# Two layer normalisations of each attention turn, moved from VectorE to ScalarE

## The edit

The eight subtract-and-multiply operations of each normalisation (VectorE) become eight ScalarE activations with a scale per partition (the inverse root) and a bias per partition (minus mean times inverse root, one new small VectorE operation for all 8 tiles). VectorE's wait for the second normalisation's output buffer moves ahead of the write of H.

```diff
+            nb, b_nb = pb("nb", [P, GT], 2), [sem(f"b_nb{e}") for e in range(2)]
...
+                    def norm(e, y, z, done):
+                        s.wait_ge(b_nb[e], 1).then_inc(b_nb[e], -1)
+                        for r in range(GT):
+                            last = nc.scalar.activation(z[:, r, :], y(r), ACT.Identity, scale=rs[e][:, r:r + 1], bias=nb[e][:, r:r + 1])
+                        last.then_inc(done, 1)
...
                         if "f" in parts:
+                            norm(0, lambda r: Xg[:, r, bass.ds(t + 1, 1), :].rearrange("p o d -> p (o d)"), z1, b_z1)
                             s.wait_ge(b_T1, 1).then_inc(b_T1, -1)
...
                         if "o" in parts:
+                            norm(1, lambda r: H[:, r, :], z2, b_z2)
                             s.wait_ge(b_T2, 1).then_inc(b_T2, -1)
...
+                    def shift(e):
+                        v.wait_ge(ln_sems["power"], 1).then_inc(ln_sems["power"], -1)
+                        nc.vector.scalar_tensor_tensor(out=nb[e][:], in0=mv[e][:, :, 0], scalar=-1.0, in1=rs[e][:],
+                                                       op0=ALU.mult, op1=ALU.mult).then_inc(b_nb[e], 1)
...
                         if "f" in parts:
-                            normalise(v, x1, mv[0], rs[0], lambda r: z1[:, r, :]).then_inc(b_z1, 1)
+                            shift(0)
                         if "o" in parts:
                             v.wait_ge(b_o, 1).then_inc(b_o, -1)
                             v.wait_ge(b_hfree, 1).then_inc(b_hfree, -1)
+                            v.wait_ge(b_z2free, 1).then_inc(b_z2free, -1)
...
                         if "o" in parts:
-                            v.wait_ge(b_z2free, 1).then_inc(b_z2free, -1)
-                            normalise(v, lambda r: H[:, r, :], mv[1], rs[1], lambda r: z2[:, r, :]).then_inc(b_z2, 1)
+                            shift(1)
```

## The program it belongs to

```python
def _layernorm(x, w, b):
    mu = jnp.mean(x, axis=-1, keepdims=True)
    var = jnp.mean((x - mu) ** 2, axis=-1, keepdims=True)
    return (x - mu) * jax.lax.rsqrt(var + EPS) * w + b
ln1 = _layernorm(hidden_states, ln1_weight, ln1_bias)
qkv = jnp.einsum('sbh,oh->sbo', ln1, qkv_weight)
...
scores = jnp.where(causal, jnp.einsum('qbhd,kbhd->bhqk', q, k) * scale, -1e30)
attn = jax.nn.softmax(scores, axis=-1)
attn_out = jnp.einsum('bhqk,kbhd->qbhd', attn, v).reshape(S_, B_, H_)
hidden_after_attn = hidden_states + jnp.einsum('sbh,oh->sbo', attn_out, proj_weight)
ln2 = _layernorm(hidden_after_attn, ln2_weight, ln2_bias).reshape(-1, H_)
logits = ln2 @ router_weight.T
probs = jax.nn.softmax(logits, axis=-1)
```

## The kernel as it stood

| | |
|---|---|
| median of the timed runs | 3365.02 us |
| span of the profiled execution | 3366.4 us |
| attention, from its first to its last VectorE operation | about 210 to 621 us of the span |
| DVE busy between 400 and 500 us | 88.33 us |
| ACT busy in the same 100 us | 17.52 us |
| POOL busy in the same 100 us | 60.00 us |
| PE busy in the same 100 us, granted clock | 43.66 us, 0.57 |
| plain ScalarE copy of 128x1024 out of PSUM (L398) | 1.01 us |
| second normalisation in the last three turns | 2.65, 5.64 and 4.03 us |

### Profiler output for the unedited kernel

How to read it: one execution, slowest core, us unless ns; L and a number is a source line. 1 busy time by engine, 2 the same in 40 slices (tenths; PEclk the granted TensorE clock), 3 DMA queues, 4 the chain that set the end, 5 groups by cost and what they waited for, 6 DMA issues and landing times. The chain is left out here.

```text
span 3366.4 us, 23947 instructions
## 1 busy us (share of the span) xinstructions
PE 1672.5 (50%) x5960; PEld 948.8 (28%) x5960; DVE 2449.8 (73%) x2543; ACT 1065.2 (32%) x1173; POOL 1928.4 (57%) x902
## 2 busy tenths in 40 slices
PE   7643443200990042314655655655656655655477
PEld 6543443100770010102222223223223222222233
DVE  4658888500113438998998998988998998998961
ACT  1111211000440023423543543533543543543422
POOL 1127556176007715786676676676676677677740
PEclk8866655555995565656877877877877877877789
DMA  1400000011442210000000000000000000000000
GB/s 49 185 0 1 0 0 0 4 49 37 155 140 62 71 40 13 0 0 0 0 10 7 4 10 7 4 10 7 3 10 6 3 10 7 4 4 7 4 7 7
DMA packets 41193, 78.60 MB, mean 23 GB/s; under 512 B 6273, under 2 KB 22841, under 8 KB 40960
## 3 DMA queue, kind: packets, MB, share of 16 engines
q1 hardware_dynamic: 32896, 61.59, 5.3%
q0 software_dynamic: 8192, 15.89, 1.7%
HBM read 40.61 MB, written 37.75 MB: 23 GB/s over the span
## 5 line engine op out<-in xcount | busy, mean ns | idle before, releaser
L1303 POOL TENSOR_TENSOR m_ch<-m_h,m_Cs 128x1024 f32<-128x1024 f32 x128 | 504.9, 3944 | 572.1 <-POOLq L1302 287.6
L1143 DVE TENSOR_TENSOR_SCAN m_h<-m_dA,m_dBx 128x1024 f32<-128x1024 f32 x256 | 727.5, 2882 | 25.2 <-DVEq L1140 25.2
L1331 PE MATMUL ps<-m_bc,m_sel 96*128 96x512 bf16 x512 | 189.0, 508 | 667.6 <-PEq L1444 610.4
L1306 POOL TENSOR_TENSOR m_ch<-m_h,m_Cs 128x1024 f32<-128x1024 f32 x128 | 385.1, 3009 | 0.0
L1003 ACT COPY m_Cs<-ps 128x1024 f32<-128x1024 f32 x128 | 129.3, 1010 | 609.6 <-ACTq L1002 609.6
L1124 DVE TENSOR_TENSOR m_dBx<-ps,m_dx 128x1024 f32<-128x1024 f32 x256 | 299.4, 1211 | 22.3 <-DVEq L1122 22.3
L1010 ACT ACTIVATE m_dA<-m_delta,m_rate 128x1024 f32<-128x1024 f32 x256 | 275.6, 1138 | 40.6 <-ACTq L1008 39.7
L1331 PEld LDWEIGHTS ps<-m_bc,m_sel 96*128 96x128 bf16 x512 | 50.6, 112 | 809.5 <-issue 794.9
L1314 POOL TENSOR_TENSOR m_acc<-m_acc,m_ch 128x1024 f32<-128x1024 f32 x88 | 252.1, 2865 | 38.8 <-POOLq L1281 27.1
L1420 PE MATMUL ps<-m_ha,wf 128*128 128x512 f32 x512 | 249.5, 642 | 4.7 <-PEq L1337 2.9
L1420 PE MATMUL ps<-m_hb,wf 128*128 128x512 f32 x512 | 247.5, 638 | 2.1 <-PEq L1337 2.1
(11 more groups left out here) (204 smaller groups left out, 3632.7 us busy)
## 6 DMA issues: line engine op xcount, KB each, us to landing
slot_rows<-zeros SPq DMA_DIRECT2D x20, 512.0 KB, 15.4
e_xe<-slot_rows SPq DMA_DIRECT2D x16, 640.0 KB, 3.9
slot_outs<-e_ye SPq DMA_DIRECT2D x32, 320.0 KB, 2.2
a_x<-x_dram SPq DMA_DIRECT2D x8, 512.0 KB, 3.9
e_we<-moe_dram SPq DMA_DIRECT2D x16, 256.0 KB, 2.8
x_mid<-X SPq DMA_DIRECT2D x8, 512.0 KB, 2.7
m_x_st<-x_mid SPq DMA_DIRECT2D x8, 512.0 KB, 3.6
m_xf<-x_mid SPq DMA_DIRECT2D x8, 512.0 KB, 3.6
```

Source lines behind the costliest of these rows:

```text
L1143: nc.vector.tensor_tensor_scan(h[:, k, :], dA[n % 2][:, k, :], dBx[n % 2][:, k, :], 0.0, ALU.mult, ALU.add).then_inc(s_h, 1)
L1303: nc.gpsimd.tensor_tensor(ch[:, 0, :], h[:, 0, :], Cs[n % 2][:], ALU.mult).then_inc(s_ch, 1)
L1306: own(nc.gpsimd.tensor_tensor(ch[:, 1, :], h[:, 1, :], Cs[n % 2][:], ALU.mult))
L1331: mm = nc.tensor.matmul(dst[:, c * BANK:(c + 1) * BANK], sel[0:96, r:r + 1].to_broadcast([96, P]), bc[q][:, c * BANK:(c + 1) * BANK], star ...
```

## Timing with the edit

Run time went down by 1.2%.

The changed kernel takes 3322.07 us (median of 4 runs, 3319.95 to 3326.57) against 3364.36 us before: ratio 0.9875, 95% interval 0.9861 to 0.9889. That is 42.3 us or 1.25% faster. The two profiled executions span 3366.4 and 3320.5 us, 45.9 us apart. A timed run lies some 2 us above its span (3322.42 us beside 3320.5 us), so the profiled execution of the kernel before was about 4 us slower than the median of its runs.

The account below looks back on a forecast made before the run. VectorE was taken to limit the attention; full turns falling from 46.7 to 36.9 us would save about 51 us over five, with opening and closing turns cancelling, giving 3314 us, between 3300 and 3328.

Parts of the forecast that it names:

- VectorE sets the attention before the change: In a full attention turn of 46.7 us, VectorE does nearly everything in one line, both normalisations included, and is the limit.
- ScalarE's normalisation, 3.8 us estimated: Eight ScalarE activations of 128x128 per normalisation, at 0.4 to 0.5 us each, were to take 3.8 us.
- The new turn of 36.9 us: A full attention turn after the change was to take 36.9 us instead of 46.7, saving about 10 us.
- VectorE's 31 us of work: VectorE's own work in a full turn, 31 us, was to fit inside the turn, so VectorE would wait for the logits.
- the stretch from the transposes of the second result to the next turn: From TensorE's transposes of the second normalisation's result to the next turn: unchanged at 16.6 us.
- The terms ahead of it: Start of a full turn: 16.5 us to the end of the scores' exponential, then 3.8 us for the second normalisation.
- 51 were forecast: The five full turns of the attention were to save about 10 us each, 51 us together.
- its quicker case of 36 us: With quicker ScalarE activations, a full turn was to take 36 us.
- Opening and closing turns cancel: In the three opening and three closing turns, gains and losses of 1 to 2 us were to cancel.
- The rival, an activation of the small tile as dear as the large one (1.20 us): Eight ScalarE activations would take 9.6 us, a turn about 49 us, the kernel 3375 us; chance of slower 0.02.

## Looking back

### Why the prediction was right in its range and 8 us too low in its time

**The main cause.** The change makes the kernel faster because it takes both normalisations out of VectorE's line, where they took 15.4 us of a full turn of 46.7 us; the turn falls by 8.1 us, not by 15. Most of the rest was never VectorE's own work: the second normalisation's eight operations took 10.2 us because they waited for GpSimd's products, above all the score products of the next turn. With the products held back until VectorE's sums were done, and nothing else changed, the eight took 2.65 us and the kernel before fell from 3365 to 3340 us. In the changed kernel the products run beside the additions of the weighted values instead, and four of these with the multiplication behind them take 10.0 us where they took 3.2 us. So 6.8 us of the 15.4 come back, and two small operations for the biases add 0.65 us.

**VectorE sets the attention before the change.** Right. Its busy time in a full turn was 41.0 of 46.7 us, and the turn fell with it.

**ScalarE's normalisation, 3.8 us estimated.** Right in kind, slightly too high: 3.17 to 3.19 us for eight. One activation of 128x128 with both scale and bias from memory lasts 0.48 us, and the next begins 0.4 us after its start. The Trainium skill, "ScalarE: Activation LUTs", section "What ACT_TABLE_LOAD costs", would make it 186 + 2 x 93 + 0.833 x 128 = 479 ns, an estimate by its figures; the trace, with 478 ns, agrees.

**The new turn of 36.9 us, with VectorE's 31 us of work inside it and VectorE waiting for the logits.** This is the step that failed. The chain over ScalarE and TensorE was sized well: with GpSimd's products held back in the changed kernel it does set the turn, which is then 36.7 us, and VectorE does wait, 5.1 us. But in the changed kernel itself VectorE ended its additions and the multiplication 2 us after the logits could be read, so the turn was 38.5 us. In the forecast's sum the term that failed is the stretch from the transposes of the second result to the next turn, put down as unchanged at 16.6 us: it took 19.3 us (399.28 to 418.62, where the next turn's first shift begins). The terms ahead of it came out 1.1 us lower than forecast, 19.2 us instead of 20.3. The 31 us for VectorE was the old turn less the two normalisations, its short idle gaps included. The busy part of that is 41.0 - 15.4 = 25.6 us, and VectorE was in fact busy for 33.1 us. The prediction treated the durations that remained on VectorE (0.83, 0.69, 0.56 us) as fixed. They were short only because the removed operations had stood under GpSimd's products in their stead. The trace before had the sign of it: the same eight operations took 10.2 us in a full turn and 2.65 us in the ninth turn of the pipeline, behind which no score products follow. With the second normalisation done twice on ScalarE, 3.2 us more on the chain cost 0.8 us a turn on average, which shows that the chain was not what held the middle turns.

The five turns therefore gave 41 us where 51 were forecast. By the forecast's own terms a turn of 36.9 us saves 9.8 us and five turns 49 us; 51 lies between this and the 53.5 us of its quicker case of 36 us.

**Opening and closing turns cancel.** Wrong by 5 us in the kernel's favour, and this hid half of the other miss. In the third turn the first normalisation took 9.4 us beside GpSimd's eight products for the values; with it gone that turn lost 6.9 us. The closing turns, where VectorE now waits for the logits, cost only 1.8 us. Outside the attention the two spans differ little: it began 2.6 us later in the changed kernel's trace, and what follows it took 2.3 us less. So 46.2 us in the attention of the profiled executions, and 42.3 us by the medians, stand against 51; the profiled execution of the kernel before was about 4 us slower than its median. That the time came within 8 us, and inside the range, owes something to luck: the gain in the third turn was not foreseen.

**The rival, an activation of the small tile as dear as the large one (1.20 us).** Not so: 0.48 us against 1.20.

**What else was ruled out.** That the moved operations cost what they show: with the second normalisation put back on VectorE alone, the kernel took 3335 us and the turn 41.6 us, 3.1 us more, though the eight operations took 10.3 us. That the chain over the other engines sets the changed turn: with the first normalisation put back alone, the turn grew by 5.1 us to 43.6 us, VectorE's time for it, where the chain would have grown by 1.6 us.

### What to carry to other kernels

A duration of a VectorE operation in a trace with a busy GpSimd can hold waiting, and how much is seen by comparing equal operations: the same eight took 10.2 us in one turn and 2.65 us in another. Before costing the removal of such an operation, take its undisturbed duration as the work, and ask which operations move under GpSimd's ones in its place. The waiting comes back only if those operations are of a kind that waits: with the first normalisation gone, next to nothing of its 5.2 us came back: the turn fell from 46.7 to 41.6 us. Where GpSimd has slack, a wait that places its products beside operations they don't disturb can give as much as moving work to another engine: here 25 us before the change and 10 us after it.

### What the runs showed of the hardware

In these traces VectorE and GpSimd take turns, instruction by instruction, where both have such operations ready. In the changed kernel the first product of 128x1024 runs on GpSimd from 397.36 to 399.7 us, and the addition of 128x512 that VectorE begins at 397.39 us ends at 400.25, that is 0.55 us after the product, although it takes 0.69 us when nothing runs beside it. The next addition (0.56 us alone) starts at 400.51, during the second product, and ends at 402.60, 0.45 us after the third product has begun at 402.15. GpSimd pays less: its five products took 9.85 us instead of the 8.84 beside the normalisation and 8.92 when held back, its six last products for the values 8.78 us instead of 7.42, and in all it was busy 2.3 us longer a turn, where VectorE's additions and multiplication lost 6.8 us. So a VectorE operation of this kind beside a stream of products lasts about as long as one product, however small it is. The number of GpSimd's instructions counts as well: beside only two products for the values the first normalisation's eight operations took 0.33 to 1.98 us each, with a median of 0.34 us. The small shift of 128x8 took 0.17 us alone and 2.18 us beside GpSimd's addition of 128x1024 in the last turn. The Trainium skill, "SBUF — State Buffer", section "Who interferes with whom", has this as an exclusive lock on the read and write ports that the two engines share, held for a whole instruction. These runs agree.

Not every VectorE operation is touched. Timeline of the changed kernel, the addition of H (one input from PSUM) beside GpSimd's weighting:

```profile
418.71 1.21 DVE L464 TENSOR_TENSOR b_H<-ps,X 128x1024 f32<-128x1024 f32 x1
418.72 3.66 POOL L356 TENSOR_TENSOR b_av<-b_attn,b_V 128x1024 f32<-128x1024 f32 x2
```

In the kernel before, where GpSimd stood idle at that moment, it takes the same time:

```profile
405.16 1.21 DVE L449 TENSOR_TENSOR b_H<-ps,X 128x1024 f32<-128x1024 f32 x1
```

Five reductions of the scores took 4.36 us in the kernel before, with the products long done, and 4.36 us in the same kernel with the products held back, where these ran over the first 1.8 us of the reductions. What waits in these traces are operations with two inputs from SBUF and the subtract-and-multiply of one SBUF input with a mean and a root per partition. The same section of the Trainium skill says that an instruction with two inputs from SBUF contends with a GpSimd instruction that reads SBUF, that a subtract-and-multiply of this kind (`tensor_scalar`) can contend, when it runs in a mode that uses both ports, and that a reduction never does on Trainium2. These runs agree; none of them shows the mode.
